# Rebuilding the weights of a pairwise-interaction layer: permuted terms copied, and added by TensorE in PSUM

### Which function is being tuned?

```python
e  = stack([tbl_f[ids[:, f]] for f in range(26)], axis=1)        # 2048 x 26 x 32
x1 = einsum('bik,bjk,hij->bhk', e,  e, W1) + b1[None, :, None]   # W1: 128 x 26 x 26
x2 = einsum('bik,bjk,hij->bhk', x1, e, W2) + b2[None, :, None]   # W2: 128 x 128 x 26
z  = sum(concatenate([x1, x2], axis=1), axis=-1)                 # 2048 x 256
h  = concatenate([z, dense_ctx], axis=1)                         # 2048 x 272
h  = maximum(h @ W_top1 + b_top1, 0)                             # 512
h  = maximum(h @ W_top2 + b_top2, 0)                             # 256
y  = h @ W_top3                                                  # 2048 x 1
```

### What was edited?

The products `V1` of one field slab hold only the columns that a triple needs (288 for the fields 10 to 25, 260 for the fields 0 to 9, in two rectangles instead of three triangles' worth of 453), fields 10 to 25 come first, and ScalarE copies all of its share without its rounding of the tables in between. The three terms of a triple are no longer added on VectorE. One term, W2 against the symmetrised W1, is formed by TensorE straight into the PSUM bank of four slabs (`own_terms`). The two others are copied from `V1` in permuted order, one by ScalarE into `SP` and by VectorE into `SM`, the rest by VectorE, and TensorE adds both through products with the identity into the same bank (`turned_terms`), which also transposes them. ScalarE and VectorE scale them out of PSUM (`scale_quad`). All of it stands in front of tile 0's octets; the first lookup moves behind these, and the loads of the constants move in front of the tables' loads.

```diff
-            for j in range(F):
-                ...
-                pe.matmul(bank[:, j % V1_BANKS, 0:V1W], w2_sb[:, j, :], w1s[:], start=True, stop=True).then_inc(s_v1, 1)
-            v1_complete(pe)
-            def weight_transposes():
-                ...
-                for i in range(QUADS):
-                    ...
-                        mm = pe.transpose(bank[:, W_BANKS[i % len(W_BANKS)], n * H:(n + 1) * H], SP[:, s, :], ident_sb[:])
+            for i, j in enumerate(V1_ORDER):
+                ...
+                if j < X:
+                    mm = pe.matmul(to[:, 0:V1_C], w2_sb[:, j, :], w1s[:, C:X], start=True, stop=True)
+                else:
+                    mine, rest = (slice(X, Y), slice(Y, F)) if j < Y else (slice(Y, F), slice(X, Y))
+                    pe.matmul(to[:, 0:OWN_XY], w2_sb[:, j, :], w1s[:, mine], start=True, stop=True)
+                    mm = pe.matmul(to[:, OWN_XY:V1_XY], w2_sb[:, j, :], w1s[:, rest, C:X], start=True, stop=True)
+                mm.then_inc(s_v1, 1)
+            def own_terms(i):
+                v1_copied(pe, F - len(W_BANKS) + i)
+                j = SLABS[4 * i] - S_1 - 1
+                spare = j < 2 * SPARED
+                pe.matmul(bank[:, W_BANKS[i], 0:4 * H], own[:, 0, :] if spare else SP[:, S_1, :], w2_sb[:, j:j + 4, :],
+                          start=True, stop=False)
+                if spare:
+                    pe.matmul(bank[:, W_BANKS[i], 0:4 * H], own[:, 1 + j // SPARED, :], w2_sb[:, 2 * XH:X, :],
+                              start=False, stop=False)
+            def turned_terms(i):
+                ahead = i in V_AHEAD
+                for n, (s, to) in enumerate(quad(i)):
+                    if not ahead and s > S_1:
+                        pe.matmul(to, SP[:, S_1, :], w2_sb[:, s - S_1 - 1, :], start=True, stop=False)
+                    elif S_XYC <= s < S_G:
+                        pe.matmul(to, own[:, 3, :], w2_sb[:, s - S_XYC, :], start=True, stop=False)
+                        pe.matmul(to, own[:, 4, :], w2_sb[:, s - S_XYC + XH, :], start=False, stop=False)
+                    both = s > S_1 or S_XYC <= s < S_G
+                    mm = pe.matmul(to, SP[:, s, :], ident_sb[:], start=not both, stop=not (ahead or both))
+                    if both:
+                        second = SM[:, s - S_1 - 1, :] if s > S_1 else SM_XY[:, s - S_XYC, :]
+                        mm = pe.matmul(to, second, ident_sb[:], start=False, stop=not ahead or n == 3)
+                mm.then_inc(s_vt, 1)
...
-            pe.wait_ge(s_cast, 6)
-            lookup(1, first=True)
+            pe.wait_ge(s_packed, 2)
+            for i in V_AHEAD:
+                own_terms(i)
+            ...
+            for i in range(QUADS):
+                if i >= len(W_BANKS):
+                    v_scaled(pe, i - len(W_BANKS))
+                turned_terms(i)
             for o in range(OCT):
                 rows0_sums(0, 0, 0, (o,))
                 rows1_sums(0, 0, 0, (o,))
-            weight_transposes()
-            z_sums(0, 0, first=True)
+            pe.wait_ge(s_cast, 6)
+            lookup(1, first=True)
+            z_sums(0, 0)
... ScalarE
-            for j in V1_ACT:
-                act.wait_ge(s_v1, j + 1)
-                act.activation(V1[:, j, :], bank[:, j % V1_BANKS, 0:V1W], ACT.Copy).then_inc(s_v1c[0], 1)
-                if j in (6, 10, 14):
-                    round_parts(j // 4 - 1)
-                ...
+            for i in V1_ACT:
+                act.wait_ge(s_v1, i + 1)
+                v1_copy(act_copy, i).then_inc(s_v1c[0], 1)
+            v1_xy_complete(act)
+            act.wait_ge(s_zeroed, 1)
+            term_runs(act_copy, 0, SP_J, RUNS_XY)
+            term_xys(act_copy, 0, SP_XYC, SP_J).then_inc(s_terms[0], 1)
...
+            round_parts(0)
+            act.activation(row_bank, rows_sb[:], ACT.Copy).then_inc(s_rows, 1)
+            round_parts(1)
+            act.wait_ge(s_cload, 16 * 4)
+            scale_quad(0)
+            scale_quad(1)
+            round_parts(2)
+            scale_quad(2)
+            scale_quad(3)
+            fill_blockdiag(0, 0, first=True, groups=range(2))
+            scale_quad(6)
+            scale_quad(7)
+            fill_blockdiag(0, 0, first=True, groups=(2,))
... VectorE
-            sum_runs(PARTS_DVE[:EARLY], 0)
-            group_operands(0, 0, 2, first=True)
-            sum_weights(dve, PARTS_XY, 0)
-            sum_runs(PARTS_DVE[EARLY:], 0).then_inc(s_add, 1)
-            dve.wait_ge(s_add, 2)
-            sum_weights(dve, PARTS_XY, 1)
-            sum_runs(PARTS_DVE, 1).then_inc(s_add, 1)
+            term_runs(dve.tensor_copy, 1, SM, RUNS_XY)
+            term_xys(dve.tensor_copy, 1, SM_XY, SM)
+            v1_complete(dve)
+            term_runs(dve.tensor_copy, 1, SM, RUNS_C)
+            term_runs(dve.tensor_copy, 0, SP_J, RUNS_C).then_inc(s_terms[1], 1)
             less_part(0)
+            group_operands(0, 0, 0)
+            less_part(1)
+            group_operands(0, 0, 1)
+            dve.wait_ge(s_cload, 16 * 4)
+            for i in V_DVE:
+                scale_quad(i)
+            group_operands(0, 0, 2, first=True)
...
```

More of the change, by code:

```diff
@@ L88 @@
 RUNS, NQ = pair_runs(C_ONE + 1, (SQUARES, NEIGHBOURS, THIRDS, FOURTHS, OCTS, LAST2))
[L91 to L100, removed]
 def run_pairs(c, l, m, dims):
@@ L135, with v1_row, v1_step, v1_rest @@
 assert 2 * XYR == P and (X - NG) * NF <= P
[L137 to L141, removed]
+OWN_XY, REST_XY = (Y - X) * F, (F - Y) * X
+V1_XY, V1_C = OWN_XY + REST_XY, X * F
+V1_CS = (F - X - 1) * V1_XY + 2 * OWN_XY + REST_XY
+V1W = V1_CS + X * V1_C
+def v1_row(a, r):
+    return V1_CS + a * V1_C + r * F if a < X else (a - X) * V1_XY + (r - X) * F
+def v1_step(lo):
+    return V1_C if lo < X else V1_XY
+def v1_rest(a, r):
+    return v1_row(a, Y if a < Y else F) + (r - (Y if a < Y else X)) * X
 DPARTS = "hhmmlh"
@@ L162 @@
 assert all(C <= f < X for f in LOOKUP) and set(RUN) < set(LOOKUP)
-assert R0 <= P and R1 <= P and N0 * Q4 * 8 <= 512 and N1 * Q4 * 4 <= 512 and V1W <= 512
+assert R0 <= P and R1 <= P and N0 * Q4 * 8 <= 512 and N1 * Q4 * 4 <= 512 and max(V1_XY, V1_C) <= 512
 DG = P // DC
@@ L236, in dlrm_program @@
         idx_all = sb("idx_all", [P, NB // P, F], I32)
-        w1s = sb("w1_sym", [P, V1W])
+        w1_b1 = sb("w1_sym", [P, F * F + 1])
+        w1s = w1_b1[:, 0:F * F].rearrange("p (l m) -> p l m", m=F)
         w1_sb = GS[:].rearrange("p x b -> p (x b)")[:, 0:F * F].rearrange("p (m l) -> p m l", l=F)
         w2_sb = T[:, 0:F, 0:P]
-        one_hot = sb("one_hot", [LR, LCH, P], BF16)
+        one_hot_f32 = sb("one_hot", [P, LCH * P // 2])
+        one_hot = one_hot_f32[0:LR].bitcast(BF16).rearrange("p (c b) -> p c b", b=P)
+        SM = one_hot_f32[:, 0:F * P].rearrange("p (j x) -> p j x", x=P)
+        SM_XY = T[:, F:F + XH, 0:P]
+        own = sb("own_weights", [P, 5, P])
         scale_sb = sb("scale", [P, NS])
@@ L270, in dlrm_program @@
                       for a in range(at + WD + WW, at + (WD + WW) * 5 // 2, (WD + WW) // 2)]
-        W2_PARTS = ((0, 2), (2, 8), (8, F))
+        W2_PARTS = ((X, X + 2), (X + 2, Y), (Y, F), (C, X))
+        V1_ORDER = [j for part in W2_PARTS for j in range(*part)]
         s_ids = sem("ids_loaded")
@@ L324, in dlrm_program @@
         HALVES = 2 * OCT
-        SLABS = [*range(S_1 + 1 + X, NS), *range(S_XYC, S_G), *range(S_1 + 1, S_1 + 1 + X), S_1, S_XY, S_G]
+        SLABS = [*range(S_1 + 1 + X, NS), *range(S_1 + 1, S_1 + 1 + X), *range(S_XYC, S_G), S_1, S_XY, S_G]
         Z2_SLABS = NS - 3
         QUADS = -(-NS // 4)
-        W_BANKS = (*T_BANK, HALF_BANK[0], TOP_BANK[0])
+        W_BANKS = (2, 3, 4, 5, 0, 1)
+        V_AHEAD = range(len(W_BANKS))
+        V_DVE = (4, 5)
+        V_ACT = [i for i in range(QUADS) if i not in V_DVE]
         COLS = (slice(0, P), slice(P, BLK))
@@ L332, in dlrm_program @@
         EVALS = BLOCKS - 1 + 2
[L334 to L364, removed]
@@ L369, in strided @@
         def strided(view, at, dims):
             return bass.AP(view.tensor, view.offset + at, [view.ap[0], *dims])
[L373 to L399, removed]
-            return ins
@@ L402, in dlrm_program @@
[L402 to L411, removed]
@@ L413, in dlrm_program, with pair_columns, term_runs @@
-        V1_BANKS = 6
[L414 to L419, removed]
+        def pair_columns(slab, at, dims):
+            ks = tuple(d[0] for d in dims)
+            return strided(slab, at, [[math.prod(ks[i + 1:]), k] for i, k in enumerate(ks)])
+        def term_runs(copy, role, slabs, runs):
+            for c, l, m, dims in runs:
+                a, r, steps = ((l, m, [(n, sl, sm) for n, sl, sm in dims]), (m, l, [(n, sm, sl) for n, sl, sm in dims]))[role]
+                j0 = 2 * SPARED if c - LO1 >= SPARE else 0
+                ks = tuple(d[0] for d in dims)
+                to = strided(slabs, j0 * slabs.ap[1][0] + c - LO1,
```

(157 more changed lines are left out.)

49 lines of the change are left out of this document (19 added, 30 removed).

### What did one profiled run look like?

The page is one execution under the profiler, slowest core; times in us unless marked ns, Lnnn a source line. Parts: engine busy times, 40 slices in busy tenths (PEclk is TensorE's granted clock), DMA queues, the critical chain, the costliest instruction groups (busy, mean ns, idle before and its releaser), DMA issues.

```text
span 478.5 us, 11222 instructions
## 1 busy us (share of the span) xinstructions
PE 441.9 (92%) x4338; PEld 411.9 (86%) x4338; DVE 329.4 (69%) x482; ACT 311.5 (65%) x800; POOL 325.8 (68%) x330
## 2 busy tenths in 40 slices
PE   5566589899999999999999999999999999999986
PEld 2223488799999999999999999999999999999985
DVE  6197899687786959594959496958778595935000
ACT  5157679685757576766666675858575766666632
POOL 5777887777777777777777777777777777760000
PEclk9977799899999999999999999999999999999999
DMA  8831002121212112121202020202111121110000
GB/s 201 227 78 20 10 12 48 14 56 15 53 15 44 25 19 47 17 49 13 54 12 54 12 54 12 54 14 51 14 38 27 20 46 17 16 14 8 1 8 0
DMA packets 25158, 17.83 MB, mean 37 GB/s; under 512 B 11481, under 2 KB 22576, under 8 KB 25136
## 3 DMA queue, kind: packets, MB, share of 16 engines
q1 hardware_dynamic: 12480, 11.97, 9.1%
q0 software_dynamic: 10432, 5.36, 8.6%
q10 hardware_dynamic: 2224, 0.21, 0.4%
HBM read 15.71 MB, written 0.01 MB: 33 GB/s over the span
## 4 chain that ended last, share of the span: by engine, by line
PE 85%; ACT 7%; SPq 3%; DMA 2%; issue 2%; DVE 2%; ACTq 0%
PE bank L582 25%; PE bank L615 23%; PE bank L568 15%; PE bank L596 7%; PE bank L640 6%; PE bank L630 3%; PE bank L631 3%; ACT blockdiag_sb L792 2%; DMA top_activations_sb<-w_top_in 2%; ACT shared_sb L878 2%; PE bank L543 1%; SPq L440 1%; PE bank L648 1%; DVE blockdiag_sb L905 1%; SPq L442 1%
## 5 line engine op out<-in xcount | busy, mean ns | idle before, releaser
L519 POOL DMA_INDIRECT embedding_sb<-tbl,idx_all_sb x326 | 325.6, 999 | 102.9 <-issue 99.0
L615 PE MATMUL bank<-sums_sb,shared_sb 128*128 128x128 f32 x1024 | 118.1, 276 | 0.0
L615 PEld LDWEIGHTS bank<-sums_sb,shared_sb 128*128 128x128 f32 x1024 | 115.6, 192 | 2.6 <-issue 2.6
L911 DVE TENSOR_TENSOR one_hot_sb<-lookup_ids_sb,bank 125x2048 bf16<-125x2048 int32 (+1 forms) x30 | 115.1, 3878 | 0.0
L778 ACT ACTIVATE sums_sb<-bank 128x432 f32<-128x432 f32 x128 | 68.0, 531 | 51.2 <-PE bank L582 49.0
L582 PE MATMUL bank<-blockdiag_sb,products_sb 128*128 128x108 f32 x512 | 66.1, 283 | 0.0
L582 PE MATMUL bank<-blockdiag_sb,shared_sb 128*128 128x108 f32 x512 | 66.0, 283 | 0.0
L582 PEld LDWEIGHTS bank<-blockdiag_sb,products_sb 128*128 128x128 f32 x512 | 61.4, 196 | 0.0
L582 PEld LDWEIGHTS bank<-blockdiag_sb,shared_sb 128*128 128x128 f32 x512 | 61.2, 196 | 0.0
L568 PEld LDWEIGHTS bank<-blockdiag_sb,products_sb 128*80 128x80 f32 x512 | 41.3, 155 | 7.7 <-ACT blockdiag_sb L792 6.0
L568 PE MATMUL bank<-blockdiag_sb,products_sb 128*80 128x44 f32 x512 | 42.0, 246 | 5.9 <-ACT blockdiag_sb L792 5.9
(11 more groups left out here) (63 smaller groups left out, 484.0 us busy)
## 6 DMA issues: line engine op xcount, KB each, us to landing
lookup_ids_sb<-ids_lookup SPq DMA_DIRECT2D x15, 384.0 KB, 3.6
embedding_sb<-tbl,idx_all_sb POOLq DMA_INDIRECT x326, 2.4
sums_sb<-w2t SPq DMA_DIRECT2D x1, 1152.0 KB, 9.9
w_top_sb<-w_top_in SPq DMA_DIRECT2D x2, 512.0 KB, 6.5
sums_sb<-gram_sb SPq DMA_DIRECT2D x64, 16.0 KB
blockdiag_sb<-tbl SPq DMA_DIRECT2D x4, 156.2 KB
sums_sb<-gram_sb SPq DMA_DIRECT2D x32, 8.0 KB
sums_sb<-w2t SPq DMA_DIRECT2D x1, 384.0 KB, 6.2
```

Of the source, the lines that this page charges most:

```text
L519: pool.indirect_dma_start(out=E[u][:, f * K:(f + 1) * K], out_offset=None, in_=tables[f], in_offset=bass.IndirectOffsetOnAxis(ap=idx_all[: ...
L615: mm = pe.matmul(z, V[rows, s, :], T[rows, s, COLS[u]], start=n in (0, Z2_SLABS), stop=n in (Z2_SLABS - 1, NS - 1))
L911: dve.tensor_tensor(one_hot[:, c:c + m * n, :].rearrange("p (f c) b -> p f c b", f=m), ids_sb[u][0:LR, i:i + m, :].unsqueeze(2).broadcast_ ...
```

### What were the times without the change?

| | |
|---|---|
| time, median of 3 runs | 481.92 us (481.32 to 486.3) |
| the profiled execution: its time, its span | 480.32 us, 478.5 us |
| busy TensorE, VectorE, ScalarE, GpSimd | 441.9, 329.4, 311.5, 325.8 us |
| chain that ended last: TensorE, ScalarE | 85%, 7% of the span |
| TensorE idle before the products `V1` (line 543), most of it for ScalarE's copies (line 742) | 19.6 us |
| VectorE idle before the transposes (line 943), for gathers | 44.0 us (even tiles' group) |

### Did it help?

Run time went down by 2.4%.

| | before | after |
|---|---|---|
| time, median | 482.36 us (4 runs, 481.32 to 486.3) | 469.96 us (4 runs, 468.93 to 472.16) |
| ratio, 95% interval | | 0.9755 (0.9719 to 0.9791) |
| profiled execution: time, span | 480.32, 478.5 us | 472.16, 470.4 us |
| tile 0, tile 1, tile 2 start on TensorE | 54.66, 86.19, 109.26 us | 48.59, 73.38, 98.21 us |
| start of the last gather | 427.96 us | 419.81 us |

The kernel is 2.4% faster, about 12 us.

A forecast was written before the change was run, and what follows sets the result against it. Where the change acts, a chain through all engines was taken to bound the kernel; 15 us saved at tile 1, limited by the gathers to about 14 and counted as 13, gave 469 us, range 465 to 475.5.

The forecast's parts named there:

- The sum on TensorE: Set-up: products 19 us from 5.6, own terms 7, turned products 14; tile 0 near 46, tile 1 near 71.
- The limit from the gathers: GpSimd's gathers, up to tile 15: about 3 us slack plus about 11 us of stalls gone cap the saving at about 14.
- about 3 us of slack at tile 15: VectorE's operands for tile 15 were ready near 437 us, so gathers leave only about 3 us to gain.
- the set-up's 15 us: Ahead of tile 1 on TensorE: start near 71 us instead of 86.19, 15 us saved.

### Why the time was near the forecast, and which steps of it missed

**The main cause.** Ahead of the first steady tile the kernel was bound by VectorE's work list, by the 17.5 us of additions and the place of the one-hot comparisons (7.7 us) together; either alone sufficed to hold tile 1. In the kernel before, leaving out the additions alone gave 481.58 us against 482.13. The new order around tile 0 alone (ScalarE's rounding of the tables behind its product copies, comparisons and first lookup behind tile 0's operands and octets, a block diagonal zeroed by VectorE, idle products that keep TensorE going) gave 484.46 against 482.12. Both together gave 467.66 us, where the whole change gave 469.96. With the additions gone the comparisons fit behind tile 0's operands without holding tile 1's. With the comparisons in front, ScalarE waits for VectorE (6.13 us ahead of its third rounding, in the kernel before), the block diagonal comes late, and tile 0 and ScalarE's copies of its sums end as late as the additions did.

**The sum on TensorE held, except for one wait.** The forecast put the products `V1`, the own terms and the turned terms at 19, 7 and 14 us, from 5.6 us on. They took 16.8 us (5.77 to 22.52), 6.9 us (to 29.39) and 15.6 us (to 44.95). Tile 0 was to start near 46 us and started at 48.59: the missing term is the 3.63 us for which TensorE waits for the block diagonal, that is for VectorE's operands behind the table's rounding. From tile 0 to tile 1 it counted 25 us, and 24.8 were measured. Here two differences cancelled: tile 0's octets took 13.5 us where 14.6 were counted, and 1.56 us of waiting for tile 1's block diagonal were not counted. Tile 1 started 12.8 us earlier than before, not 15.

**The reason given for that sum was only half right.** The forecast named ScalarE's rounding amid the product copies as what held the products, and the additions as what the change takes away. The products were indeed held. But with the rounding moved behind the copies, in the kernel before, they were whole 17.7 us earlier and tile 0 started at 54.53 instead of 54.66 us, with a time of 482.54 us. The same move put VectorE's first rounding 5.5 us later, and the comparisons and operands behind it with it. A long wait in the engine that ends the chain can be removed for nothing if what follows it waits as long for another engine.

**The limit from the gathers was seen, but put too high and in the wrong place.** The forecast took 11 us off GpSimd's stalls, counted about 3 us of slack at tile 15, and put the limit at 14; that it then counted 13 has no reason in it. The last gather came 8.15 us earlier (427.96 to 419.81 us). With the additions alone left out it came 8.97 us earlier: the stalls beside them, 11.8 us over the usual 0.94 a gather, were all but gone, and about 2.5 us of that was lost again to small stalls in later tiles. In the kernel after, the copies on VectorE stall gathers too: between 19.4 and 25.6 us three took 1.56, 1.17 and 2.90 us, 2.8 us over the usual 0.94 each. And the limit is met at the first tiles. Tile 2's gathers let VectorE go on 9.5 us earlier (97.75 to 88.25 us), TensorE had had about 1.5 us of slack there (the block diagonal was full at 107.6 us), and so tile 2 started 11.05 us earlier (109.26 to 98.21 us), after a wait of 3.22 us. Tile 1's wait of 1.56 us came from the gathers as well. With six gathers fewer the two tiles started at 71.72 and 93.13 us, with no such waits, and the kernel took 465.84 us; with six more it took 477.1 us. That the gathers come earlier is thus needed for more than half of the gain, though by itself, in the kernel before, it brought nothing.

The Trainium skill (SBUF — State Buffer, section "Who interferes with whom") says that a VectorE instruction with two SBUF inputs contends with a GpSimd instruction that reads SBUF. For the gathers that GpSimd issues this case agrees: beside the additions, which have both inputs in SBUF, one gather took 7.46 us, and without them none in that stretch took over 1.29 us. The same page of the Trainium skill, in its section "SBUF: two separate sides", says that fp32 copies on VectorE from SBUF to SBUF keep GpSimd from writing the descriptors of its DMAs. The 2.90 us beside the copies agrees with that; no run here took the copies away alone.

**A cost that was not counted.** Behind the wait for tile 2 the granted clock was 0.87 from 90 to 100 us, part of that at the lower of its two levels, and the first octet's two groups took 2.35 and 3.73 us instead of 1.28 and 2.01: 2.8 us lost besides the 3.22 us of waiting. With six gathers fewer the clock was 1.00 there.

**How much of the agreement is luck.** The forecast counted 13 us, and the medians differ by 12.4. But in the profiled pair 12.8 us at tile 1 became 11.05 us at tile 2 and 8.15 us from the second octet of tile 2 to the end. Three terms were counted too high or not at all (the set-up's 15 us, the gathers' 14, the lower clock). The traces account for two thirds of the gain of the medians; that the medians came within a microsecond of the forecast is in part luck.

**What stays open.** The spans of the two profiles differ by 8.1 us, the medians by 12.4 us. The rows account for the pair of spans (11.05 us at tile 2, less 2.8 us at the lower clock). How the other executions differ from the profiled ones was not seen. Whether products of identity and term are worth anything over transposes, once VectorE's list is short, was not measured by itself: tile 1 started at 73.38 us with them (71.72 with six gathers fewer) and at 75.12 us with the old transposes, but the kernel with the old transposes had earlier gathers and did not wait at tile 2. Nor was the new order without the additions tried without the idle products.

### What carries over to other kernels?

In a set-up in which several engines wait for each other, write out the work list of each engine up to the first steady tile, and take the longest one as the bound, not the wait that looks longest. Removing work and moving work can each be worth nothing and together be worth everything, so try the pair. When a faster set-up lets the main engine start earlier, look at the stream that was just in time before, here the gathers, at the first tiles and not at the last: of 7.5 us of gathers added here, 7.1 showed in the time, and the lower clock behind a wait is paid as well.

### What did the runs show of the hardware?

A pause of 3.2 us ahead of tile 2 cost TensorE nearly as much again (2.8 us): the granted clock was 0.50 from 98 to 104 us, and a group of 16 instructions took 3.73 us instead of 2.01. In the kernel before with the rounding moved, TensorE paused from 28 to 45 us and for 5.5 us ahead of tile 0, and the granted clock was 0.50 from 60 to 70 us, in the midst of tile 0's octets, though TensorE was busy all that time; tile 1 then started at 91.56 us instead of 86.19, though tile 0 had started at the same time. That is the profiled execution, with 485.71 us one of the longer ones; the median was 482.54.
